# One GNN + PEER-FFN kernel: edges padded in front by whole tiles, and the first node state written as one transfer

### What is the reference?

```python
dst = minimum((1250 * uniform(40000) ** 2.0).astype(int32), 9999)     # then sorted, src with it
# GNN: n = 1250, 4 heads of 64, HID = 256; every node also has an edge to itself
x  = rms_norm(layernorm(x)) * rms_w @ W_down                         # 1024 -> 256
xl, xr = (x @ Wl), (x @ Wr)                                            # per head 64
msg   = xl[src] + xr[dst]
e     = einsum('ehd,hd->eh', where(msg > 0, msg, 0.2 * msg), att)
m     = segment_max(e, dst);  p = exp(e - m[dst])
alpha = p / (segment_sum(p, dst)[dst] + 1e-16)
out   = segment_sum(alpha[..., None] * xl[src], dst)                   # per node 4 x 64
x1    = x + out.reshape(n, 256) @ W_up
# FFN on layernorm(x1): queries, top 8 of 128 keys twice, top 8 of the 64 sums,
# experts' down and up rows weighted by softmax, plus silu(h Wg) * (h Wu) @ Wd
```

### What does the change do?

Two edits that touch each other only through the padding and the layout of the state.

1. `front`, the number of padding edges ahead of the real ones, goes from -40000 mod 1024 = 960 to the whole tiles in it, 7 x 128 = 896. The padding behind grows by 64, the number of tiles (384) stays.
2. The sums and maxima of a node lie side by side in SBUF (`nodes`, 2 x 132 numbers a node) and in DRAM (`state_rows` is [node, half, 132] and no longer [half, node, 132]). The first state goes out as one transfer of 264 numbers a row, the last one comes back as five transfers and no longer ten, with the maxima in it. `m_all` moves out of `arena`, so what lies behind it there begins 176 B earlier. Semaphore counts and VectorE's access patterns follow.

```diff
--- before.py
+++ after.py
@@ -83,8 +83,10 @@
 
         xs = sb("xs", [P, NT, D])
 
-        slot4 = sb("slot4", [P, (NT + 1) * HEADS * SLOT + KH * D])
-        acc_all = slot4[:, KH * D:].rearrange("p (t h s) -> p t h s", t=NT + 1, h=HEADS)
+        slot4 = sb("slot4", [P, (NT + 1) * 2 * ST + KH * D])
+        nodes = slot4[:, KH * D:].rearrange("p (t a s) -> p t a s", t=NT + 1, a=2)
+        acc_all = nodes[:, :, :, 0:HEADS // 2 * SLOT].rearrange("p t a (i s) -> p t a i s", s=SLOT)
+        m_all = nodes[:, :, :, HEADS // 2 * SLOT:ST]
         wup_s = slot4[:, 0:KH * D].rearrange("p (k n) -> p k n", k=KH)
         ident = sb("ident", [P, P])
         ident_b = sb("ident_b", [P, P], BF16)
@@ -119,7 +121,6 @@
 
 
         att_b = carve(KH * HEADS).rearrange("p (k h) -> p k h", k=KH)
-        m_all = carve((NT + 1) * HEADS).rearrange("p (t h) -> p t h", t=NT + 1)
 
 
         visits = carve(2 * (MAXV + 1), I32).rearrange("p (a v) -> p a v", a=2)
@@ -263,7 +264,7 @@
         Z_BANK = 5
         xl_dram = nc.dram_tensor("xl_rows", (NT * P, XW), F32, kind="Internal").ap()
         xr_dram = nc.dram_tensor("xr_rows", (ROWS, 3 * HID), BF16, kind="Internal").ap()
-        state_dram = nc.dram_tensor("state_rows", (2, ROWS, ST), F32, kind="Internal").ap()
+        state_dram = nc.dram_tensor("state_rows", (ROWS, 2, ST), F32, kind="Internal").ap()
         comp_dram = nc.dram_tensor("comp_rows", (NT, P, COMP), F32, kind="Internal").ap()
 
 
@@ -485,7 +486,7 @@
                 sp.dma_start(xr_w[u][WN:P, 0, :], xr_dram[bass.ds(b, WN), 2 * HID:3 * HID]).then_inc(xr_in[u], 16)
 
             def rows_at(b):
-                return [state_dram[a, bass.ds(b, WN), :] for a in range(2)]
+                return [state_dram[bass.ds(b, WN), a, :] for a in range(2)]
 
             def load_state(b):
                 for a, rows in enumerate(rows_at(b)):
@@ -499,20 +500,17 @@
 
             def sp_front(at, after, then, far):
                 sp_edges(at)
-                for a in range(2):
-                    rows = state_dram[a, :, :].rearrange("(t p) s -> p t s", p=P)
-                    sp.dma_start(rows[:, :, 0:HH * SLOT], acc_all[:, :, a * HH:(a + 1) * HH, :].rearrange("p t h s -> p t (h s)")).then_inc(state_stored, 16)
-                    sp.dma_start(rows[:, :, HH * SLOT:ST], m_all[:, :, a * HH:(a + 1) * HH]).then_inc(state_stored, 16)
+                sp.dma_start(state_dram.rearrange("(t p) a s -> p t (a s)", p=P), nodes.rearrange("p t a s -> p t (a s)")).then_inc(state_stored, 16)
                 sp_edges(after)
                 sp_edges(then)
                 sp_edges(far)
-                sp.wait_ge(state_stored, 64)
+                sp.wait_ge(state_stored, 16)
 
 
             def sp_both(at, before, after, then, far):
                 b_out, b_in = base_of(sp, before.v - 1), base_of(sp, before.v)
                 store_state(before.v - 1, b_out)
-                sp.wait_ge(state_stored, 32 * before.v + 96)
+                sp.wait_ge(state_stored, 32 * before.v + 48)
                 sp.sem_inc(sp_turn, 1)
                 load_state(b_in)
                 if far is not None:
@@ -521,20 +519,19 @@
             def sp_last(at):
                 b_out, b_in = base_of(sp, at.v - 1), base_of(sp, at.v)
                 store_state(at.v - 1, b_out)
-                sp.wait_ge(state_stored, 32 * at.v + 96)
+                sp.wait_ge(state_stored, 32 * at.v + 48)
                 sp.sem_inc(sp_turn, 1)
                 load_state(b_in)
                 store_state(at.v, b_in)
-                sp.wait_ge(state_stored, 32 * at.v + 128)
+                sp.wait_ge(state_stored, 32 * at.v + 80)
                 sp.sem_inc(sp_turn, 1)
 
             with nc.allow_non_contiguous_dma(reason="rows of a node"):
                 run_visits(sp, sp_front, sp_both, sp_last)
             phase(sp, 2)
             for g in range(NG):
-                for a in range(2):
-                    sp.dma_start(acc_all[:, 2 * g:2 * g + 2, a * HH:(a + 1) * HH, :].rearrange("p t h s -> p t (h s)"),
-                                 state_dram[a, 2 * g * P:(2 * g + 2) * P, 0:HH * SLOT].rearrange("(t p) n -> p t n", p=P)).then_inc(acc_back[g], 16)
+                sp.dma_start(nodes[:, 2 * g:2 * g + 2, :, :].rearrange("p t a s -> p t (a s)"),
+                             state_dram[2 * g * P:(2 * g + 2) * P, :, :].rearrange("(t p) a s -> p t (a s)", p=P)).then_inc(acc_back[g], 16)
             sp.dma_start(wq_s, wq_t.rearrange("(k p) n -> p k n", p=P)).then_inc(fw2_in, 16)
             sp.dma_start(wg_s, wg_t.rearrange("(k p) n -> p k n", p=P)).then_inc(fw2_in, 16)
             sp.dma_start(wu_s, wu_t.rearrange("(k p) n -> p k n", p=P)).then_inc(fw2_in, 16)
@@ -979,17 +976,16 @@
             dve.tensor_tensor(e_self.rearrange("p (t h) -> p t h", h=HEADS), e_self.rearrange("p (t h) -> p t h", h=HEADS), e_lin, ALU.add)
             dve.drain()
             dve.tensor_copy(m_self, e_self)
-            dve.memset(m_all[:, NT, :], 0.0)
-            dve.memset(acc_all[:, NT, :, :], 0.0)
-            dve.drain()
-            dve.tensor_copy(m_all[:, 0:NT, :].rearrange("p t h -> p (t h)"), m_self)
+            dve.memset(nodes[:, NT, :, :], 0.0)
+            dve.drain()
+            dve.tensor_copy(m_all[:, 0:NT, :, :], m_self.rearrange("p (t a i) -> p t a i", t=NT, a=2))
             dve.tensor_tensor(p_self, e_self, m_self, ALU.subtract).then_inc(sz_ready, 1)
             dve.wait_ge(sp_ready, 1)
-            p_b = p_self.rearrange("p (t h o) -> p t h o", h=HEADS, o=1)
+            p_b = p_self.rearrange("p (t a i o) -> p t a i o", t=NT, a=2, o=1)
             for t in range(NT):
-                dve.tensor_tensor(acc_all[:, t, :, 0:HD], xl[:, t, 0:HID].rearrange("p (h d) -> p h d", h=HEADS),
-                                  p_b[:, t, :, :].broadcast_to((P, HEADS, HD)), ALU.mult)
-            dve.tensor_copy(acc_all[:, 0:NT, :, :].rearrange("p t h s -> p (t h) s")[:, :, HD], p_self)
+                dve.tensor_tensor(acc_all[:, t, :, :, 0:HD], xl[:, t, 0:HID].rearrange("p (a i d) -> p a i d", a=2, d=HD),
+                                  p_b[:, t, :, :, :].broadcast_to((P, 2, HH, HD)), ALU.mult)
+            dve.tensor_copy(acc_all[:, 0:NT, :, :, HD], p_b[:, :, :, :, 0])
 
             for s in (drow_free, fold_done):
                 dve.sem_inc(s, 1)
@@ -1028,7 +1024,7 @@
             def dve_factor(at):
                 v = at.v
                 dve.wait_ge(state_in, 32 * v + 32)
-                dve.wait_ge(state_stored, 32 * v + 96)
+                dve.wait_ge(state_stored, 32 * v + 48)
                 m_old, m_new = state[:, HH * SLOT:ST], state_out[:, HH * SLOT:ST]
                 dve.tensor_tensor(m_new, m_old, cmax[at.par], ALU.max)
                 dve.drain()
@@ -1107,15 +1103,15 @@
                 t2 = bass.ds(2 * g, 2)
                 if isinstance(g, int) and g == 0:
                     for s in acc_back:
-                        dve.wait_ge(s, 32)
-                dve.tensor_scalar(rden, acc_all[:, t2, :, HD], 1e-16, None, ALU.add)
+                        dve.wait_ge(s, 16)
+                dve.tensor_scalar(rden.rearrange("p i (a h) -> p i a h", a=2), acc_all[:, t2, :, :, HD], 1e-16, None, ALU.add)
                 dve.drain()
                 dve.reciprocal(rden, rden)
                 dve.drain()
                 for i in range(2):
-                    last = dve.tensor_tensor(o_s[:, i, :].rearrange("p (h d) -> p h d", h=HEADS),
-                                             acc_all[:, bass.ds(2 * g + i, 1), :, 0:HD].rearrange("p o h d -> p (o h) d"),
-                                             rden[:, i, :].rearrange("p (h o) -> p h o", o=1).broadcast_to((P, HEADS, HD)), ALU.mult)
+                    last = dve.tensor_tensor(o_s[:, i, :].rearrange("p (a h d) -> p a h d", a=2, d=HD),
+                                             acc_all[:, bass.ds(2 * g + i, 1), :, :, 0:HD].rearrange("p o a h d -> p (o a) h d"),
+                                             rden[:, i, :].rearrange("p (a h o) -> p a h o", a=2, o=1).broadcast_to((P, 2, HH, HD)), ALU.mult)
                 last.then_inc(o_ready, 1)
 
             def dve_residual_and_norm(g, last_group=False):
@@ -1626,7 +1622,7 @@
     from concourse.bass_utils import run_bass_kernel_spmd
 
     edges = 128 * 128
-    front = -len(src) % 1024
+    front = -len(src) % 1024 // 128 * 128
     pad = -(front + len(src) + 1024) % edges + 1024
 
     def by_partition(edges):
```

### What does the profiler show before the change?

How to read it: one execution, slowest core, us unless ns; L and a number is a source line. 1 busy time by engine, 2 the same in 40 slices (tenths; PEclk the granted TensorE clock), 3 DMA queues, 4 the chain that set the end, 5 groups by cost and what they waited for, 6 DMA issues and landing times.

```text
span 1676.1 us, 26752 instructions
## 1 busy us (share of the span) xinstructions
PE 1430.1 (85%) x8510; PEld 979.3 (58%) x8510; DVE 1124.8 (67%) x3331; ACT 393.0 (23%) x628; POOL 431.4 (26%) x421
## 2 busy tenths in 40 slices
PE   3953888787778787467999999979999999999997
PEld 1741555555545554334877877765767676767673
DVE  6762676767677675445477686867767686777773
ACT  0101454555455444212211121110100000000000
POOL 1004788888888887000000000000000000000000
PEclk9986889999999998778999999989999999999999
DMA  5027555555555558160100002331032121010121
GB/s 199 0 84 138 153 151 161 144 160 148 161 144 159 146 163 116 24 230 0 65 15 14 28 14 79 119 117 57 28 107 79 56 81 56 28 57 29 57 104 47
DMA packets 89310, 155.71 MB, mean 93 GB/s; under 512 B 28140, under 2 KB 55532, under 8 KB 89264
## 3 DMA queue, kind: packets, MB, share of 16 engines
q1 hardware_dynamic: 68144, 91.47, 17.0%
q0 software_dynamic: 21120, 63.66, 14.8%
HBM read 136.03 MB, written 19.05 MB: 93 GB/s over the span
## 4 chain that ended last, share of the span: by engine, by line
PE 51%; DVE 3%; PEld 1%; issue 1%; ACT 1%; DMA 0%; DVEq 0%; SPq 0%; PEldq 0%; ACTq 0%
PE ps L1589 16%; PE ps L1571 14%; PE ps L1532 12%; PE ps L1554 3%; PE ps L1499 3%; PE ps L1541 1%; PE ps L1580 1%; DVE arena L1261 1%; DVE arena L1269 1%; PEld ps L1571 1%; PE ps L1508 1%; PEld ps L1554 0%; ACT arena L720 0%; DVE xs L1127 0%; DVE xs L1287 0%
## 5 line engine op out<-in xcount | busy, mean ns | idle before, releaser
L1589 PE MATMUL ps<-slot,arena 128*128 128x512 f32 x480 | 212.3, 601 | 5.3 <-DVE arena L1281 2.9
L597 POOL DMA_INDIRECT slot<-xl_rows,arena x176 | 203.8, 1158 | 50.2 <-issue 48.6
L597 POOL DMA_INDIRECT arena<-xl_rows,arena x176 | 201.4, 1145 | 50.5 <-issue 48.6
L1571 PE MATMUL ps<-arena,slot 128*128 (+2 forms) x960 | 206.6, 376 | 2.9 <-ACT arena L771 2.9
L1571 PEld LDWEIGHTS ps<-arena,slot 128*128 128x128 f32 x960 | 182.5, 191 | 23.6 <-issue 3.7
L1261 DVE SCALAR_TENSOR_TENSOR arena<-arena 128x128 f32<-128x128 f32 x640 | 171.5, 346 | 12.6 <-DMA arena<-comp_rows 8.8
L1589 PEld LDWEIGHTS ps<-slot,arena 128*128 128x128 f32 x480 | 92.5, 193 | 116.1 <-issue 112.5
L1269 DVE SCALAR_TENSOR_TENSOR arena<-arena 128x128 f32<-128x128 f32 x480 | 136.8, 347 | 8.9
L1532 PE MATMUL ps<-arena,slot 128*128 (+2 forms) x640 | 136.7, 374 | 2.2 <-ACTq L377 2.2
L1532 PEld LDWEIGHTS ps<-arena,slot 128*128 128x128 f32 x640 | 121.5, 190 | 15.9 <-ACTq L377 2.6
L1287 DVE TENSOR_TENSOR xs<-xs,ps 128x2048 f32 (+1 forms) x20 | 45.8, 2288 | 126.2 <-PE ps L1589 125.8
(11 more groups left out here) (242 smaller groups left out, 2079.7 us busy)
## 6 DMA issues: line engine op xcount, KB each, us to landing
arena<-comp_rows SPq DMA_DIRECT2D x40, 576.5 KB, 3.7
arena<-in_dst SPq DMA_DIRECT2D x44, 512.0 KB
slot<-in_down_t POOLq DMA_DIRECT2D x3, 2048.0 KB, 8.7
slot<-in_up POOLq DMA_DIRECT2D x3, 2048.0 KB, 10.3
comp_rows<-arena SPq DMA_DIRECT2D x10, 576.5 KB, 3.0
xs<-in_x SPq DMA_DIRECT2D x4, 1024.0 KB, 10.4
out<-xs SPq DMA_DIRECT2D x4, 1024.0 KB
state_rows<-arena SPq DMA_DIRECT2D x90, 33.0 KB
```

What stands on the lines that cost most here:

```text
L597: pool.indirect_dma_start(gath[u][:, t, :], None, xl_dram[:, :], bass.IndirectOffsetOnAxis(ap=idx[u][:, t:t + 1], axis=0)).then_inc(g_in[u ...
L1571: last = pe.matmul(banks(6, 2)[:, j * GT:j * GT + n], dn_s[q][:, k, j * P:(j + 1) * P], hg[:, k, :], start=(k == 0), stop=(k == KD - 1))
L1589: last = pe.matmul(banks(2 + 2 * i + n), v_t[:, b, i * P:(i + 1) * P], up_s[q][:, b, n * 512:(n + 1) * 512], start=(b == 0), stop=(b == EB ...
```

### How long did it take before?

| | us |
|---|---|
| three runs | 1681.43, 1676.35, 1681.67; median 1681.43 |
| the profiled execution: time, span | 1678.09, 1676.1 |
| TensorE matmul busy | 1430.1 (85%) |
| VectorE busy | 1124.8 (67%) |
| GpSimd busy | 431.4 (26%), all but some 5 us of it before 670 us |
| ScalarE busy | 393.0 (23%) |
| edge stage | 128 to 710.75 |

### What happened to the run time?

Faster: a run takes 4.9% less time than it did.

The changed kernel takes 1598.27 us (median of three runs, 1595.49 to 1600.72) against 1681.43: a ratio of 0.9514, interval 0.9477 to 0.9551. The forecast was 1602. The profiled execution has a span of 1598.9 us, 77.2 less than before; the forecast was 76.5.

A forecast was written before the change was run, and what follows sets the result against it. GpSimd's descriptor making was taken to bound the edge stage, TensorE being busy after it. Savings of 62 + 12 + 2.5 = 76.5 us gave 1601.6 from the profiled 1678.1 or 1604.9 from the median; forecast 1602, range 1594 to 1613.

The forecast's parts named there:

- The count of visits: Edge stage: with 896 padding edges in front, 40 visits in 10 turns instead of 44 in 11.
- The third rival: Edge stage: the count stays over 40 and 11 turns stay, giving 1664 us; chance 0.05.
- The price of the four visits: Edge stage: four fewer visits save 62 us (60 to 64), 48 for GpSimd and 14 for the jam.
- a jam behind same-row gathers: End of edge stage: void visits all gather one row, 13.85 us a visit, delaying state stores and loads; 14 us.
- The second rival: The jam belongs to the stage's end and moves to visits 37 to 39: 14 us lost, 1616; chance 0.06.
- The head: Start of edge stage: one state transfer instead of four lets visit 1 start 12 us earlier (5 to 14.3).
- The first rival: Stage's head: visit 1's index load still lands late, at about 149; gain 5 us, 1609 in all; chance 0.16.
- the split of the stretch: First state's four transfers: 8-B rows take 4.5 to 5 us each time, 520-B rows 5 then 8 us.
- The reading that they alone made the idle time: Stage's head: by the under-512-B rule alone, the 8-B rows cause all idle time before visit 1; gain 14.
- The way back: Stage's end: the state returns in five transfers instead of ten, saving 2.5 us (0 to 3).
- the fourth rival: Edge stage: interleaved state rows move more slowly, so store, load and factor set the rate; over 1678 us; chance 0.02.
- Two terms that stood at nothing: Setup before the edge stage and everything behind it: no change expected, with 2 us either way for the arena.

The follow-up runs named there:

- state_only: The changed kernel with 960 padding edges in front again (44 visits), the state still in one transfer: 1661.66 us, ratio 0.9904 to the kernel before.
- front_only: The kernel before with 896 padding edges in front, its four state transfers unchanged: 1618.91 us, ratio 0.9639 to the kernel before.
- before_wrap: The kernel before with the padding edges' sources taken from real edges, no longer all node 0: 1655.60 us, ratio 0.9867 to the kernel before.
- plus_8B: The changed kernel with two more transfers behind the state's, 1408 rows of 8 B each to a scratch tensor: 1619.98 us, ratio 0.9649.
- plus_520B: The changed kernel with two more transfers behind the state's, 1408 rows of 520 B each to a scratch tensor: 1617.86 us, ratio 0.9629.
- the other comparison: The changed kernel with its first state in two transfers of 528-B rows (1607.63 us), set against the changed kernel and the kernel before.
- stores_last: The kernel before with its four first-state transfers moved behind the loads of visits 1 to 3: 1676.06 us, ratio 0.9981.
- after_wrap: The changed kernel with the padding edges' sources taken from real edges: 1597.07 us, ratio 0.9518 to the kernel before.
- after_wrap5: after_wrap run again beside the changed kernel on the same chip: 1602.02 us, ratio 0.9546, against the changed kernel's 1601.83.
- extra_turn: The changed kernel with one turn too many, four void visits all reading node 0's row: 1670.71 us, ratio 0.9944 to the kernel before.

### Why was the prediction right, and where it was not?

**The count of visits.** Right: 40 visits, 320 gathers, and 44 visits again in `state_only`. It rests on the inputs alone. `front_only` shows that this half of the change is worth 61 us of stage. The third rival, that 11 turns stay, is out.

**The price of the four visits.** Forecast 62, found 62.3 in the trace of the changed kernel and 59.6 in that of `front_only`. The way to it held too: from the store of visit 37's state to the end of the stage are 633.06 - 612.35 = 20.7 us, where 20.6 were read from the end of the kernel before. From the end of GpSimd's last gather (602.57) to the end of the stage are 30.5 us where 28 were forecast: in this trace visit 39's eight gathers are done in 10.5 us, in the kernel before they took 12.7 (607.48 to 620.14), and the end of the stage does not come earlier for it. That part of the price is a jam behind same-row gathers, 14 us, is shown by `before_wrap`, where it is 15.6. A hit within 0.3 us is closer than these marks repeat: from visit 39's start to the end of the stage, four traces of kernels with 40 visits and one transfer take 38.7 to 41.6 us. The second rival, a jam of the stage's end whatever it gathers, falls with that run, and with the changed kernel, whose longest wait there is 2.7 us.

**The head.** Forecast 12 us, found 11.9 (12.2 in `state_only`); visit 1's start was put at 142.5 - 127.97 = 14.5 us behind the first load and is at 14.6. The first rival, with 5 us, did not come. It had visit 1's indices in only after visit 0's gathers. In the changed kernel they are in at 141.09, and the second half of visit 0's gathered rows, for which TensorE waits, comes at 146.74:

```profile
146.74 1.97 PE L1378 MATMUL ps<-ident,arena 128*128 128x128 f32 x8 [2.65 <-DMA arena<-xl_rows,arena]
```

The Trainium skill (DMA: Bandwidth & Descriptors, § Queues, rings and completion order) says that an engine goes round its rings a packet at a time. No view here shows the turns themselves; the two times show that they did not hold the index load back until the gathers were through.

The step under it failed: the split of the stretch, 4.5 to 5 us for each transfer of 8-B rows and 5 and 8 us for those of 520 B. `plus_8B` shows 7.5 us each for the small rows and `plus_520B` 6.9 for the long ones, and the 8.0 and 3.9 us of the other comparison fit no single price. That the term still came out at 12 is in part luck. What carried it is that one transfer is left, a quarter of the rows, and that GpSimd can't start visit 1 before it is done with visit 0, which bounds the gain at 14.3. The heads repeat less well than the hit suggests: 26.5 and 28.9 with four transfers, 13.1 to 14.6 with one. And the transfers are only part of the cause: with them unchanged, `before_wrap` has a head 6.5 us shorter, so half of the gain at the head could be had from visit 0's same-row gathers instead.

The Trainium skill (DMA: Bandwidth & Descriptors, § Specifications) says that under 512 B the engine reads, modifies and writes. Small rows that are as dear as rows 65 times as long agree with that, though no run shows that it is the reason. The reading that they alone made the idle time does not hold: `plus_520B`, whose added rows are all over 512 B, has 15.9 us of it.

**The way back.** Forecast 2.5, found 1.4. The issue is as forecast, 2.46 us for five. But the last load lands 4.44 us after its issue and not 3.2. The forecast had carried the old landing time over, from a transfer of 133 KB in a series of ten at 0.5 us each; now there are twice the bytes at the same distance. That this is the reason was not tried apart.

**The rest.** 38 visits in the middle took 2.1 us less (449 to 453 us in all traces but that of `stores_last`), no sign of the fourth rival: the longest wait for the state is 2.7 us. Two terms that stood at nothing were not: +1.9 us from TensorE's first instruction behind the stage to the end, and -1.5 us before the stage. For the first, the four traces with the old layout have 956.1 to 958.5 us there and the ten with the new one 955.1 to 963.0; the arena's move, allowed for with 2 us, could be in it, but no run tries it.

The second is no fixed effect of the change: `after_wrap` and `after_wrap5` are one kernel, and their stages begin at 126.5 and at 128.0. It goes with TensorE's granted clock. At 52.7 us stand 16 transposes, 3.45 us before and 1.97 after. In the seven traces in which they take under 2 us, with the clock at 1.00 (2.4 GHz) all the way from 42 to 58 us, the stage begins at 126.5; in the other seven, where the clock is partly at 1.2 GHz in that stretch, they take 2.7 to 3.6 us and it begins at 128.0 to 128.2. All four traces with the old layout are among these; whether that is chance is open. In the 8 us up to 42 TensorE was busy for 4.0 us in both kernels, and then its clock was 0.57 up to 46 us before and 1.00 after. The windows at the transposes show 0.80 and 1.00 (third column from the end), first of the kernel before,

```profile
50.00:54.00 4.00, 1.37 (x7) 1.26 (x7) 3.00 (x7) 0.02 (x1) 0.00 (x0) 0.80 0.00 0
```

and then of the changed one.

```profile
50.00:54.00 4.00, 1.69 (x14) 1.29 (x13) 3.00 (x7) 0.03 (x1) 0.00 (x0) 1.00 0.00 0
```

The span fell by 77.2 us and the medians by 83.2 and 75.5 in the two measurements; the three runs of before scatter by 5 us, so the first figure is no sign of a term that was missed. That the sum of 76.5 lies so near 77.2 is in part luck as well: 1.7 us from terms put at nothing make up for 1.1 us missing at the way back.

### What carries over to other kernels?

Where a loop's count depends on data, work out the count for the inputs before and after any shift of the chunks: here 64 edges of padding decided over a turn of four visits. Look at what the surplus iterations do: here gathers from one repeated row delayed the loads and stores beside them, 17.3 us a void visit, and padding indices that wrap round brought that down to GpSimd's own 12. In a queue written by hand, do not price a transfer by its bytes: 22 KB in short rows held up the loads behind them as long as 1.46 MB in long ones. Look at what stands behind it.

### What did the runs show of the hardware?

- Gathers of 1024 rows of 1040 B, all from one and the same row of `xl_rows` in DRAM, took 13.85 us a visit in the kernel before, with the DMA engines 0.94 busy at 93 GB/s (in `extra_turn` 0.93 and 1.00 at 131 and 137). From different rows they hide behind GpSimd's 11.9 us, at 0.55 to 0.60 and 152 to 159 GB/s. Making the padding read different rows saved 24 us of 1679.
- Beside such gathers, a transfer of 1408 rows of 8 B held visit 1 up for 7.5 us and one of 1408 rows of 520 B for 6.9 us, with two of them behind the state's one transfer. In the kernel before two of 8-B rows came to 8.0 us together.
- The next load in SP's queue behind three or four such transfers took 5.3 us (before), 5.9 (`plus_8B`), 6.8 (`plus_520B`) and 11.3 (`front_only`) to issue instead of 0.35; in `before_wrap`, where the gathers read different rows, 3.3. The queue itself stands, so the loads behind that one are late too.
